# Eight-head local attention: softmax quotients formed before the transposes, output products turned and moved to the key projection's bank

### What is the reference?

```python
x = x + conv(layernorm(x)) + omega * layernorm(x)   # kernel of 512 taps per channel, by FFT in the reference
y = layernorm(x)
for l in range(2):
    h = shift_token(y)                  # half of the channels comes from the token before
    q, k, v = split(h @ wqkv[l])        # 8 heads of 64
    q, k = rotary_xpos(l2norm(q) * qs[l], l2norm(k) * ksc[l])
    # windows of 64 queries, each with 128 keys: the window before and its own
    sim = einsum('bhwid,bhwjd->bhwij', q * 8, look_around(k))
    attn = softmax(where(mask, -max, sim))
    y = y + einsum('bhwij,bhwjd->bhwid', attn, look_around(v)) @ wo[l]
    h = (shift_token(y) - mean) / sqrt(var + 1e-5) * lg[l] + lb[l]
    a, g = split(h @ w1[l] + b1[l])
    y = y + (a * gelu(g)) @ w2[l] + b2[l]
return x + y
```

### What does the change do?

- The exponentials are written back to the score bank, with each row's sum taken by the same instruction (`accum_out`). VectorE inverts the sums and multiplies, half a block (four heads) at a time, and writes the quotients to SBUF for the transposes. The next block's scores wait for these products, where they waited for the exponentials.
- The value products have their operands exchanged: the values are the weights and the transposed quotients move, so that the outputs come out transposed. The column of ones, the division after the products, and the four output transposes per block are gone. All 16 products of a block are one step, `val`, in the bank of the key projection, ahead of one copy.
- The taps of the convolution are made in two halves of 64 rows with one doubling less; the products of the spectra have storage of their own; the MLP biases are made per layer.
- TensorE's fillers are 20 groups of 2 at the start where they were 12 groups of 4, and 8 groups (`warmend`) at the end.
- Every engine has a new list. In TensorE's new list `tpe` and `tpo` of a block stand together, with `score` of the next block behind them.

```diff
-DOUBLINGS = 7
-WARM = 4
+DOUBLINGS = 6
+SHIFT = WINDOW
+SHIFTS = LEN // SHIFT
+WARM = 2
...
 PE_ORDER = """
...
-tin5 upa0 tpe3 valo3 vale3 upb0 kproj5 upc0 qproj5 tout2 tq4 tk4 tout3 score4 wout2 vproj5 wout3 tpo4 tpe4 tin6 valo4
-vale4 tk5 tin7 tq5 qproj6 score5 kproj6 down0 vproj6 tpe5 mt1 tpo5 tout4 vale5 valo5 upa1 upb1 qproj7 upc1 kproj7
...
+val3 wout3 tin6 vproj5 tpe4 tpo4 qproj6 val4 tk5 tq5 mt1 kproj6 tin7 upa1 upb1 upc1 score5 wout4 kproj7 qproj7 vproj6
+down1 tq6 tk6 tpe5 tpo5 score6 val5 wout5 tin8 vproj7 tpe6 tpo6 qproj8 val6 tk7 tq7 mt2 kproj8 tin9 upa2 upb2 upc2
...
+warmend0 warmend1 down7 warmend2 warmend3 warmend4 warmend5 warmend6 warmend7
...
             def q_free():
                 need(pe, q_rot, issued["qproj"])
-                need(pe, o_done, issued["vale"])
 
             def k_free():
                 need(pe, k_rot, issued["kproj"])
-                need(pe, o_done, issued["valo"])
+                need(pe, ot_copied, issued["val"])
 
             def v_free():
...
                 need(pe, v_copied, issued["vproj"])
-                need(pe, ot_copied, issued["tout"])
...
+            def warmend(n):
+
+                if n == 0:
+                    need(pe, odd_scaled, TOTAL)
+                for k in range(WARM):
+                    nc.tensor.matmul(p_s[0:2 * HEADS, 512:512 + 2 * P], minus_half[:, :],
+                                     minus_half[:, 0:1].broadcast_to([P, 2 * P]), start=True, stop=True)
...
                 for g in range(GROUPS):
-                    nc.tensor.matmul(p_t[:, g * TAPS * CHANNELS:(g + 1) * TAPS * CHANNELS], waves[:, g, :],
-                                     spread[:, g, :, :].rearrange("p a c -> p (a c)"), start=(g == 0), stop=True, skip_group_check=True)
+                    for h in range(2):
+                        nc.tensor.matmul(p_t[h * SHIFT:(h + 1) * SHIFT, g * TAPS * CHANNELS:(g + 1) * TAPS * CHANNELS], waves[:, g, :],
+                                         spread[:, g, h, :, :].rearrange("p a c -> p (a c)"), start=(g == 0), stop=True,
+                                         skip_group_check=True)
...
             def score(m):
                 b = m % BLKS
-                need(pe, even_exp, m)
-                need(pe, odd_exp, m)
+                need(pe, even_scaled, m)
+                need(pe, odd_scaled, m)
...
             def tpe(m):
-                need(pe, even_exp, m + 1)
+                need(pe, even_scaled, m + 1)
...
-            def values(m, a):
+            def val(m):
                 b = m % BLKS
+                k_free()
+                need(pe, even_copied, m + 1)
+                need(pe, odd_copied, m + 1)
                 need(pe, vs_in[b], 16 * (2 if b else 1) * (m // BLKS + 1))
-                for j in range(PAIRS):
+                for p in range(PAIRS):
                     for v, vals in ((0, Vs), (1, V)):
-                        at = a * 512 + j * VW
-                        last = nc.tensor.matmul(p_qk[v * DH:(v + 1) * DH, at:at + VW],
-                                                pT[:, m % 2, a * PAIRS + j, v * WINDOW:(v + 1) * WINDOW],
-                                                vals[:, b, 2 * j + a, :], start=True, stop=True)
-                return last
...
-            def tout(m):
-                need(pe, o_done, m + 1)
-                v_free()
-                for p in range(PAIRS):
-                    last = nc.tensor.transpose(p_v[:, p * P:(p + 1) * P], O[:, m % 2, p * P:(p + 1) * P], ident[:, :])
-                last.then_inc(ot_mm, 1)
+                        at = 512 + p * P + v * WINDOW
+                        for a in range(2):
+                            last = nc.tensor.matmul(p_qk[a * DH:(a + 1) * DH, at:at + WINDOW], vals[:, b, 2 * p + a, :],
+                                                    pT[:, m % 2, a * PAIRS + p, v * WINDOW:(v + 1) * WINDOW], start=True, stop=True)
+                last.then_inc(pv_mm, 1)
...
             def exponent(m, a):
                 for j in range(a * PAIRS, (a + 1) * PAIRS):
-                    last = nc.scalar.activation(pS[:, m % 2, j, :], p_s[:, j * P:(j + 1) * P], ACT.Exp, bias=nmax[:, m % 2, j:j + 1])
+                    block = p_s[:, j * P:(j + 1) * P]
+                    last = nc.scalar.activation(block, block, ACT.Exp, bias=nmax[:, m % 2, j:j + 1],
+                                                accum_out=den[:, m % 2, j:j + 1])
                 return last
...
             def cout(m):
-                need(act, ot_mm, m + 1)
+                need(act, pv_mm, m + 1)
                 need(act, wo_mm, m - 1)
-                nc.scalar.activation(OT[:, m % 2], p_v[:, :].rearrange("p (c t) -> p c t", c=PAIRS), ACT.Copy).then_inc(ot_copied, 1)
+                nc.scalar.activation(OT[:, m % 2], p_qk[:, 512:1024].rearrange("p (c t) -> p c t", c=PAIRS), ACT.Copy).then_inc(ot_copied, 1)
...
-            def recip(m):
-                need(dve, even_pv, m + 1)
-                need(dve, odd_pv, m + 1)
-                need(dve, o_done, m)
-                nc.vector.reciprocal(rden[:, :, :], values_out()[:, :, :, DH]).then_inc(rden_done, 1)
-
-            def norm(m):
+            def scale(m, a):
+                heads = slice(a * PAIRS, (a + 1) * PAIRS)
+                exp_done, rden_done, read = ((even_exp, even_rden, even_mm), (odd_exp, odd_rden, odd_mm))[a]
+                need(dve, exp_done, m + 1)
+                nc.vector.reciprocal(rden[:, m % 2, heads], den[:, m % 2, heads]).then_inc(rden_done, 1)
                 need(dve, rden_done, m + 1)
-                need(dve, ot_mm, m - 1)
-                nc.vector.tensor_tensor(O[:, m % 2, :].rearrange("p (h a d) -> p a h d", a=2, h=PAIRS), values_out()[:, :, :, 0:DH],
-                                        rden[:, :, :].unsqueeze(3).broadcast_to([P, 2, PAIRS, DH]), ALU.mult).then_inc(o_done, 1)
+                need(dve, read, m - 1)
+                return nc.vector.tensor_tensor(pS[:, m % 2, heads, :], p_s[:, a * 512:(a + 1) * 512].rearrange("p (h j) -> p h j", h=PAIRS),
+                                               rden[:, m % 2, heads].unsqueeze(2).broadcast_to([P, PAIRS, P]), ALU.mult)
```

More of the change, by code:

```diff
@@ L71 @@
[L71 to L75, removed]
@@ new lines @@
+madd1 rotq7 maxe6 maxo6 adda5 sce6 lo8 sco6 mstat2 rotq8 mlo2 sumsq8 clamp8 rotk8 lo9 maxo7 maxe7 hida2 hidb2 adda6
+hidc2 sco7 rotk9 sce7 sumsq9 clamp9 rotq9 maxe8 madd2 maxo8 wonelo1 adda7 sce8 sco8 lo10 mstat3 rotq10 mlo3 sumsq10
+clamp10 rotk10 lo11 hida3 maxo9 maxe9 adda8 hidb3 hidc3 sco9 rotk11 sce9 sumsq11 rotq11 clamp11 madd3 maxe10 maxo10
+adda9 sce10 sco10 lo12 mstat4 rotq12 mlo4 sumsq12 clamp12 rotk12 lo13 maxo11 hida4 maxe11 hidb4 hidc4 adda10 sco11
+rotk13 sce11 sumsq13 rotq13 clamp13 maxe12 madd4 maxo12 adda11 sce12 sco12 lo14 mstat5 rotq14 mlo5 sumsq14 lo15
@@ L117 @@
+sck6 wqkvlo4 wqkvlo5 rnorm7 addk7 addq7 sck7 scq7 mrstd2 mnorm2 addq8 rnorm8 addk8 scq8 sck8 addk9 rnorm9 sck9 addq9
+scq9 mrstd3 mnorm3 addq10 rnorm10 addk10 scq10 sck10 addk11 rnorm11 addq11 sck11 scq11 mrstd4 mnorm4 addq12 rnorm12
+addk12 scq12 sck12 addk13 rest4 rnorm13 addq13 sck13 scq13 rest5 mrstd5 mnorm5 addq14 rnorm14 addk14 scq14 sck14
+addk15 rnorm15 addq15 sck15 scq15 mrstd6 mnorm6 rest6 mrstd7 mnorm7 rest7
 """
@@ L184, in build_program @@
         carry = tapsT[:, :, :].rearrange("p a d -> p (a d)")
-        products = waves[:, :, :].rearrange("p g t -> p (g t)").rearrange("p (i n) -> p i n", i=4)
+        product = sb("product", [P, 2, 2 * SPAN])
+        carried_products = spread[:, :, :, :, :].rearrange("p g h a c -> p (g h a c)").rearrange("p (i n) -> p i n", i=2)
+        products = [product[:, 0], product[:, 1], carried_products[:, 0], carried_products[:, 1]]
         ln_st = sb("ln_st", [P, PAIRED, 2, CB, 6])
@@ L210, in build_program @@
         pT = sb("pT", [P, 2, HEADS, P])
[L211 to L214, removed]
+        V = sb("V", [P, BLKS, HEADS, DH])
+        Vs = sb("Vs", [P, BLKS, HEADS, DH])
+        den = sb("den", [P, 2, HEADS])
+        rden = sb("rden", [P, 2, HEADS])
         OT = sb("OT", [P, 2, PAIRS, P])
@@ L480, in backb, with tbias @@
                 backward(1).then_inc(second_back, 1)
-            def tbias(s):
-                pe.wait_ge(w1_ins, 16 * LAYERS)
-                pe.wait_ge(b_in, 16)
+            def tbias(l):
+                if l == 0:
+                    pe.wait_ge(w1_ins, 16 * LAYERS)
+                    pe.wait_ge(b_in, 16)
                 v_free()
-                for l in range(LAYERS):
-                    for g in range(2):
-                        for t in range(HT):
-                            rows = min(P, HID - t * P)
-                            at = (l * 2 + g) * HT + t
-                            last = nc.tensor.matmul(p_v[0:rows, at:at + 1], w1_in[:, l, g, t * P:t * P + rows], lb[:, l:l + 1],
-                                                    start=True, stop=True)
+                for g in range(2):
+                    for t in range(HT):
```

(61 more changed lines are left out.)

135 lines of the change are left out of this document (60 added, 75 removed).

### What does the profiler show before the change?

The page is one execution under the profiler, slowest core; times in us unless marked ns, Lnnn a source line. Parts: engine busy times, 40 slices in busy tenths (PEclk is TensorE's granted clock), DMA queues, the critical chain, the costliest instruction groups (busy, mean ns, idle before and its releaser), DMA issues.

```text
span 253.1 us, 6610 instructions; the slowest of 8 cores (249.1 to 253.1 us)
## 1 busy us (share of the span) xinstructions
PE 228.4 (90%) x2266; PEld 181.7 (72%) x2266; DVE 155.3 (61%) x372; ACT 146.4 (58%) x330; POOL 172.8 (68%) x168
## 2 busy tenths in 40 slices
PE   8999989999899988999989999699899999898574
PEld 3399547767777767787868888487678688777564
DVE  1702827469485787948857882985479497652421
ACT  2021005117275758888787885879496868586220
POOL 1809386989969999956992994699369859960210
PEclk9977998599999999999999999999999999999955
DMA  4996300000121021003101120202001020040000
GB/s 116 233 262 169 126 10 3 0 1 5 30 51 42 12 55 29 0 13 76 26 10 45 27 50 14 53 3 51 4 3 31 19 63 1 13 108 0 15 19 21
DMA packets 13705, 11.42 MB, mean 45 GB/s; under 512 B 6845, under 2 KB 10858, under 8 KB 13674
## 3 DMA queue, kind: packets, MB, share of 16 engines
q1 hardware_dynamic: 13674, 11.00, 17.8%
HBM read 5.70 MB, written 0.52 MB: 25 GB/s over the span
## 4 chain that ended last, share of the span: by engine, by line
PE 57%; POOL 12%; issue 9%; ACT 7%; DVE 7%; DMA 4%; SPq 2%; POOLq 0%; DVEq 0%; ACTq 0%
PE p_qk L375 6%; PE p_qk L588 6%; PE p_v L375 5%; PE p_s L419 5%; POOL rn L1186 5%; PE p_small L616 4%; PE p_s L563 4%; PE p_t L375 4%; PE p_small L659 3%; ACT pS L751 3%; PE p_v L607 2%; POOL qk L1169 2%; PE p_t L579 2%; PE p_t L572 2%; PE p_t L538 2%
## 5 line engine op out<-in xcount | busy, mean ns | idle before, releaser
L1186 POOL TENSOR_TENSOR rn<-ss,minus_half 128x16 f32<-128x16 f32 x16 | 46.6, 2911 | 8.8 <-DVE ss L989 7.8
L751 ACT ACTIVATE pS<-p_s,nmax 128x128 f32<-128x128 f32 x128 | 35.8, 387 | 8.1 <-DVE nmax L993 7.7
L1169 POOL TENSOR_TENSOR qk<-t,rn 128x512 f32<-128x512 f32 x32 | 32.8, 1044 | 1.2 <-POOL rn L1186 1.0
L375 PE MATMUL p_qk<-wqkv,hT 128*128 128x512 f32 x96 | 29.0, 425 | 2.6 <-issue 2.1
L959 DVE TENSOR_TENSOR t<-p_qk,tab 128x512 f32<-128x512 f32 x32 | 21.9, 686 | 10.4 <-ACT sq L713 6.0
L1159 POOL TENSOR_TENSOR t<-t 128x512 f32<-128x512 f32 x16 | 20.5, 1280 | 8.0 <-DVE t L963 8.0
L993 DVE TENSOR_REDUCE nmax<-p_s 128x4 f32<-128x512 f32 x32 | 21.0, 685 | 7.0 <-PE p_s L563 6.9
L419 PE MATMUL p_s<-minus_half 128*16 128x256 f32 x96 | 24.1, 405 | 0.9 <-POOL minus_half L1090 0.9
L1164 POOL TENSOR_TENSOR t<-t 128x512 f32<-128x512 f32 x16 | 20.4, 1278 | 4.2 <-DVE t L963 4.1
L1190 POOL TENSOR_TENSOR mrs<-mrs,minus_half 128x2 f32<-128x2 f32 x8 | 5.6, 705 | 25.3 <-DVE mnm L1044 25.1
L375 PEld LDWEIGHTS p_qk<-wqkv,hT 128*128 128x128 f32 x96 | 17.1, 197 | 7.1 <-issue 4.2
(11 more groups left out here) (116 smaller groups left out, 524.3 us busy)
## 6 DMA issues: line engine op xcount, KB each, us to landing
Vs<-V SPq DMA_DIRECT2D x28, 130.0 KB, 2.4
wqkv_in<-in_wqkv_dram SPq DMA_DIRECT2D x2, 768.0 KB, 7.9
w_in<-in_w_dram SPq DMA_DIRECT2D x2, 341.0 KB, 8.6
x<-in_x_dram SPq DMA_DIRECT2D x4, 128.0 KB, 11.4
wave<-in_wave_dram SPq DMA_DIRECT2D x1, 512.0 KB, 4.4
back<-in_back_dram SPq DMA_DIRECT2D x1, 512.0 KB, 5.7
tab<-in_rope_dram SPq DMA_DIRECT2D x1, 512.0 KB, 12.9
wo<-in_wo_dram SPq DMA_DIRECT2D x1, 512.0 KB, 10.8
```

The lines of the kernel that those rows point to most:

```text
L375: last = nc.tensor.matmul(out, weights(a), moving(b), start=(k == 0), stop=(k == 2))
L751: last = nc.scalar.activation(pS[:, m % 2, j, :], p_s[:, j * P:(j + 1) * P], ACT.Exp, bias=nmax[:, m % 2, j:j + 1])
L1169: return nc.gpsimd.tensor_tensor(qk[:, m % 2, cols].rearrange("p (h d) -> p h d", d=DH), t1[:, m % 2, cols].rearrange("p (h d) -> p h d", ...
L1186: nc.gpsimd.tensor_tensor(rn[:, m % 2, :], ss[:, m % 2, :], minus_half[:, :], ALU.pow).then_inc(rn_done, 1)
```

### How fast was the old version?

| | before |
|---|---|
| time, median of 3 runs | 254.31 us (253.98 to 256.41) |
| profiled execution, time | 254.85 us |
| profiled execution, span of the slowest core | 253.1 us (all cores 249.1 to 253.1) |
| PE (TensorE matmul) busy | 228.4 us, 90% |
| PEld (weight loads, overlap PE) busy | 181.7 us, 72% |
| DVE (VectorE) busy | 155.3 us, 61% |
| ACT (ScalarE) busy | 146.4 us, 58% |
| POOL (GpSimd) busy | 172.8 us, 68% |
| chain that ended last | PE 57%, POOL 12%, issue 9%, ACT 7%, DVE 7%, DMA 4% |

### What was expected?

The prediction took TensorE to bound the middle of the run, ScalarE next. From 254.3 us it took 7.8, added 3.5 of idle time for 250.0, then 0.8 for longer exponentials: 250.8 us, range 243 to 260.

### Faster or slower?

Run time went up by 14.2%.

The changed kernel takes 291.16 us (median of 4 runs, 290.20 to 292.15) where the kernel before takes 255.36 us. The ratio is 1.142, with a 95% interval of 1.131 to 1.153. It is slower by 14%; 250.8 us was predicted. The four times of the kernel before are 253.98, 254.31, 256.41 and 263.03 us; the last is an execution in a slower state of the chip, and the ratio leaves such executions out.

What follows compares the result with a forecast made beforehand.

Steps and rivals of the forecast that it cites:

- In the middle of the run TensorE bounds the kernel: Mid-run: TensorE busy 23.9 of 25 us from 110 to 135 us and 21.0 of 25 from 160 to 185, at full clock.
- 7.8 us off for the output transposes: TensorE's chain: four output transposes per block, 0.49 us, are taken away; 16 blocks give back at most 7.8 us.
- Start and end I leave unchanged, within 1 us: Start and end of the kernel: no change counted, within 1 us.
- As latency ... 0.6 us of new idle time for 8 blocks: TensorE behind every second score step: 0.6 us new idle for 8 blocks, 5 us, say 3.5 after what other waits hide.
- one wait, scores to odd transposes: Between scores and odd transposes: maxima 0.69, eight exponentials 2.18, quotient about 0.9, together 3.8 us, against about 3.2 of other work.
- The strongest way to a slower kernel: ScalarE: row sums lengthen each exponential 0.15 us, 1.2 per block, making it the bound, about 260 us; no separate chance given.
- the quotients cost VectorE 22.1 us instead of 11.0 and fit as work: VectorE: two half products and two inversions add about 0.9 us per block, 14 in all; fits, busy 17.8 of 25.
- the value products cost no more than before: TensorE's value products: they keep their number and nearly their size, so nothing was counted for them.

### Why was the prediction wrong?

The main cause of the measured outcome is in two parts of like size. First, about 15 us: in the changed kernel four of eight cores ran some 160 us at a granted clock of 0.8 and ended at 284.0 to 288.4 us (held cores, below), the others at 269.1 to 273.9. Second, 16 us: on core 5, which was not held, the stretch from the first to the last score takes 183.2 us instead of 167.1. Of these, 10.4 us are lost once, between the first and the fourth of the sixteen score steps, and 5.0 us over the next ten blocks. This second part stays when the whole division is left out; it goes with the new engine lists or what else came with them, and which of these costs it stays open. Some 4 us more stand at the end.

**"In the middle of the run TensorE bounds the kernel": the step that failed first.** The forecast read 23.9 of 25 us busy as a bound and took 7.8 us off for the output transposes. But all lists were replaced with the change, and the forecast gave the new order no term but one wait. From the fourth to the fourteenth score step of core 5 TensorE's busy time fell by 2.1 us, from 102.9 to 100.8 us, and its idle time grew by 7.2, so the work taken away gave nothing back. The chain of the new kernel leaves TensorE again and again: one odd block's scores wait for the up projections of a norm whose residual was finished just before, 23.3 us for two blocks, of which TensorE's pieces are about 10. In the old kernel the chain ran through TensorE's groups end to end for 15.5 us, and yet two blocks at the same place took 23.2 us; so even there the busy share did not say what the pace would be. The Trainium skill, in "Perfetto Trace Analysis", section Identifying the Most-Contended Engine, says that matmul busy time is not a good measure of how close TensorE is to its roofline. The traces agree: in the same 125 us a core held at a clock of 0.81 was busy for 121.5 us with 1227 products, and one at full clock for 115.6 with 1329.

**"Start and end I leave unchanged, within 1 us": failed, and by most.** At the start the first score came 1.3 us earlier on core 5, but the fourth score step came 9.2 us later, 42.7 us behind the first instead of 32.3. In the changed kernel and all its variants 41.6 to 44.1 us pass there on cores that are not held, whether the row sums, the whole division or the wait for the MLP's token shift were left out or steps moved apart; in the kernel before and its variants it is 32.3 to 34.3. So the loss goes with the new lists or with what else came with them (turned value products, halved taps), and neither with the sums nor with the quotients; the old lists with the new arithmetic were not tried, and which of its parts costs it stays open. The new list has the first MLP's up projections ahead of the fourth score step, and TensorE's clock is at 0.5 there for 3.4 to 10.2 us, where the kernel before has no such fall. At the end, taking out the eight filler groups brought 3.5 to 4 us back; two groups stand ahead of the last down projection and six run on for 5.4 us behind it.

The clock did not stay what it was either. With nothing but four filler groups moved behind the taps, the kernel before took 274.9 us instead of 254.8, and two to six cores fell to 0.8 in 6 of 6 executions, beside none in 7 without the move. The place of the fillers is thus enough to bring the stretch on. With the fillers moved back ahead of the taps, the changed kernel took 278.4 us on the same chip and no core fell in 4 executions, but it was not run there unedited, and on a third chip a changed kernel with early fillers had it in 7 of 7 executions, and the kernel before in 1 of 7. So the fillers' place is not the only condition, and that it is what brought the stretch on in the changed kernel is likely and not shown.

**"As latency ... 0.6 us of new idle time for 8 blocks": the size failed, by the wrong kind of count.** The forecast priced one wait, scores to odd transposes, at 3.8 us; in the chain of the new kernel it is 5.7 (from 169.0 to 174.8 us), as ScalarE does other steps among the exponentials. Yet with the row sums left out the score stretch stayed at 183.2 us; with the whole division left out it was 185.3; with dependent steps moved apart in TensorE's list, 184.2, the idle time only changing its place. With the wait for the MLP's token shift left out, a round of 23.3 us became 3.4 us shorter, and the ten blocks in the middle gained 2.2 us where 17 were to be had: the chain then ran through the copy of the values, SyncE's shift of a coming block's input and the transpose of that input, 22.7 us for two blocks. So at least two paths of nearly the same length lie side by side. No run shortened both, so how much both together would give back is not shown.

**The strongest way to a slower kernel, longer exponentials by the row sum, about 260 us: the cost was nearly right and the bound was not.** Each sum does bring a read of 223 ns, 28.6 us in all; as the reads overlap with other work ScalarE was busy 14.2 us longer than before the change, and 11.3 us of this went with the sums left out, some 0.1 us for each exponential where 0.15 was feared. But ScalarE did not bound the kernel, and the pace without the sums was the same.

**What held:** the quotients cost VectorE 22.1 us instead of 11.0 and fit as work, and the value products cost no more than before.

### What carries over to other kernels?

When a change replaces the lists of the engines, the old kernel's bound says nothing about the new one: follow a round from a step to its next turn through the new list, and add the latencies of all engines and transfers on it. Take the time between like steps apart by stage before speaking of a pace: here two thirds of the stretch's loss fell between the first and the fourth of sixteen steps, and the average over all of them hid it. Compare cores with like clock falls: with the wait for the shift left out core 5 alone shows 1.5 us gained in the stretch, where cores with like falls show 4. On all cores of a chip look at the spans and clocks core by core before reading any line; here moving four groups of fillers behind the taps was enough, in the kernel before, to lower TensorE's clock on two to six cores from about 35 to 195 us. A removal that moves nothing can be a sign of a second path of the same length: look for it in the chain of the run without the first, and remove both before either is called harmless.

### What did the runs show of the hardware?

The granted clock has a third level beside 0.5 and 1.0. It set in between 19 and 46 us, came to neighbouring cores (2 and 3, 6 and 7, 0 and 1, 4 and 5) at the same time, and ended after some 160 us with attention still running (in the changed kernel at 186 us on cores 6 and 7, at 206 us on cores 2 and 3). On all 18 held cores of the six traces that have any it lasted 158 to 161 us, whatever the kernel and the onset. The Trainium skill, "TensorE: Matmul & The Clock Gate", section Seeing it yourself, describes a peak-current limiter that takes a whole die to 13/16 of the clock, 0.8125, while the load lasts. The level agrees with the 0.81 of these windows. The extent does not: in the changed kernel pairs of cores of both dies fell while their neighbours on the same die kept 1.00 (in the kernel before with late fillers it was the four cores of one die), and the stretch ended under load.

A row sum taken with the exponential is an instruction of its own in the trace, 223 ns for one column, 28.6 us for 128 of them. ScalarE's busy time grew by half of that, from 146.0 to 160.2 us on core 5, and fell to 148.9 with the sums left out, as the reads overlap with other instructions.
